# Taking scores of a symmetric product from kept exponentials turned by PE

**Trace summary.** The page is one execution under the profiler, slowest core; times in us unless marked ns, Lnnn a source line. Parts: engine busy times, 40 slices in busy tenths (PEclk is TensorE's granted clock), DMA queues, the critical chain, the costliest instruction groups (busy, mean ns, idle before and its releaser), DMA issues.

```text
span 481.0 us, 8977 instructions
## 1 busy us (share of the span) xinstructions
PE 468.9 (97%) x3551; PEld 308.1 (64%) x3551; DVE 382.1 (79%) x600; ACT 319.5 (66%) x375; POOL 60.3 (13%) x75
## 2 busy tenths in 40 slices
PE   7889999999999999999999999999999999999995
PEld 7556676766767676666767676676764444444484
DVE  4899999999999999999999999999974043221363
ACT  5989887989798898979888897988862000000000
POOL 5811010110110020020102002000100000000011
PEclk9999999999999999999999999999999999999998
DMA  8999999999999999979995997950052000111102
GB/s 199 93 119 116 120 108 110 108 127 180 92 129 152 113 120 147 112 99 94 159 159 45 152 105 116 94 123 22 0 175 75 15 23 24 43 44 45 44 24 65
DMA packets 101530, 46.78 MB, mean 97 GB/s; under 512 B 69376, under 2 KB 98944, under 8 KB 101504
## 3 DMA queue, kind: packets, MB, share of 16 engines
q0 software_dynamic: 20064, 16.78, 42.8%
q1 hardware_dynamic: 81152, 29.63, 30.9%
q10 hardware_dynamic: 288, 0.07, 0.1%
HBM read 73.99 MB, written 22.81 MB: 201 GB/s over the span
## 4 chain that ended last, share of the span: by engine, by line
PE 90%; DVE 4%; DMA 4%; issue 1%; POOL 0%; POOLq 0%; SPq 0%; DVEq 0%
PE psum L1002 23%; PE psum L1062 22%; PE psum L1006 12%; PE psum L981 11%; PE psum L980 11%; PE psum L979 11%; DVE E L715 1%; DMA adjT<-adj_bytes 1%; DMA adjT<-in_x 1%; DMA adj_bytes<-in_adj 1%; DVE el L723 1%; PE psum L1078 1%; DMA uT<-x_parts 1%; DVE uT L595 1%; DVE xaug L787 1%
## 5 line engine op out<-in xcount | busy, mean ns | idle before, releaser
L1002 PE MATMUL psum<-xaug,eh 128*128 128x257 f16 x1024 | 184.7, 274 | 2.1 <-DVE uT L595 1.6
L473 ACT ACTIVATE E<-psum,sc 128x1024 f32<-128x1024 f32 x128 | 154.4, 1206 | 36.5 <-PE psum L981 35.5
L1006 PE MATMUL psum<-xaug,el 128*128 128x129 f16 x1024 | 175.7, 221 | 0.0
L715 DVE SCALAR_TENSOR_TENSOR E<-E,adjT 128x1024 f32<-128x1024 f32 x128 | 156.1, 1219 | 10.0 <-ACT E L473 9.1
L723 DVE SCALAR_TENSOR_TENSOR el<-E,eh 128x1024 f16<-128x1024 f32 x128 | 155.7, 1217 | 0.0
L482 ACT ACTIVATE eh<-E 128x1024 f16<-128x1024 f32 x128 | 134.6, 1051 | 3.8 <-DVE E L715 3.4
L1002 PEld LDWEIGHTS psum<-xaug,eh 128*128 128x128 f16 x1024 | 99.4, 98 | 28.5 <-DVE el L723 2.2
L1062 PE MATMUL psum<-adjT,uT 128*128 128x512 fp8e4 (+1 forms) x576 | 112.3, 355 | 0.5 <-DMA uT<-x_parts 0.5
L1006 PEld LDWEIGHTS psum<-xaug,el 128*128 128x128 f16 x1024 | 100.3, 98 | 14.0
L979 PE MATMUL psum<-uT 128*128 (+1 forms) x256 | 97.1, 379 | 0.0
L980 PE MATMUL psum<-uT 128*128 (+1 forms) x256 | 97.0, 379 | 0.0
(11 more groups left out here) (83 smaller groups left out, 187.2 us busy)
## 6 DMA issues: line engine op xcount, KB each, us to landing
adj_bytes<-in_adj POOLq DMA_DIRECT2D x27, 512.0 KB, 11.4
adj_bytes<-in_adj POOLq DMA_DIRECT2D x9, 256.0 KB, 7.1
x_rows<-x SPq DMA_DIRECT2D x8, 256.0 KB, 3.3
E<-x_rows SPq DMA_DIRECT2D x8, 256.0 KB, 3.0
out<-E SPq DMA_DIRECT2D x16, 128.0 KB, 2.2
x_parts<-x1p SPq DMA_DIRECT2D x7, 256.0 KB, 4.1
adjT<-in_x SPq DMA_DIRECT2D x3, 512.0 KB, 6.8
uT<-x_parts SPq DMA_DIRECT2D x2, 512.0 KB, 5.6
```

Of the source, the lines that this page charges most:

```text
L473: nc.scalar.activation(E[:, m % RING, :, :], S[m % 2], ACT.Exp, bias=col(C_BB), scale=col(C_BS)).then_inc(e_done, 1)
L715: nc.vector.scalar_tensor_tensor(out=e, in0=e, scalar=EPRE, in1=mask_bytes(b, m), op0=ALU.mult, op1=ALU.min).then_inc(masked, 1)
L1002: return nc.tensor.matmul(O[t][:, 0:XC], eh[:, s, a, cols], xaug[:, j, :], start=start, stop=stop)
L1006: return nc.tensor.matmul(O[t][:, 0:D + 1], el[:, s, a, cols], xaug[:, j, 0:D + 1], start=False, stop=False)
```

**Timings so far.**

- time, median of 3 runs: 483.49 us
- span of the profiled execution: 481.0 us
- PE busy: 468.9 us (97%)
- DVE busy: 382.1 us (79%)
- ACT busy: 319.5 us (66%)
- chain that ended last: PE 90%, DVE 4%, DMA 4%
- granted TensorE clock, 20 to 460 us: 1.00
- six products of the scores (L979 to L981): 768, 379 ns each, overlapped
- products of `weigh` (L1002, L1006): 2048, 274 and 221 ns each, overlapped
- exponential (L473) / high part (L482), ACT: 128 each, 1206 / 1051 ns
- mask (L715) / low part (L723), DVE: 128 each, 1219 / 1217 ns

**Computes.**

```python
# x: 4096 x 128, adj: 4096 x 4096 of zeros and ones, the diagonal set
norm2 = jnp.linalg.norm(x, axis=1, keepdims=True)
cos = beta[0] * (x @ x.T) / (norm2 @ norm2.T + 1e-07)
P = jax.nn.softmax(cos + (1.0 - adj) * -1000000000.0, axis=1)
x = layernorm(x + P @ x)
return layernorm(x + adj @ (x @ weight))
```

**Patch.** The scores of rows c against columns b are the transpose of those of rows b against columns c. For 18 combinations (c, b) with c < b the exponentials of block c's two pairs against b's columns are written to a mask slot that is not in use (its mask comes later, or is used up) instead of the ring. In block b the two pairs against c's columns take their scores from there: PE turns them with eight f32 transposes of 128x128 into S, ACT copies S to the ring with the scale, and DVE masks the copy with a minimum alone. The masks of blocks 0, 1 and 2 are overwritten so and loaded again in the second layer, whose blocks go in the order 3 to 7, 0, 1, 2. The loops over blocks on PE and DVE are written out.

```diff
+    KEPT = {(0, 1): (4, 0), (1, 2): (4, 0), (0, 2): (4, 1), (0, 3): (5, 0), (1, 3): (5, 1), (1, 4): (6, 0), (2, 4): (6, 1),
+            (2, 3): (0, 0), (2, 5): (0, 1), (3, 4): (0, 0), (3, 5): (1, 0), (3, 6): (1, 1), (4, 5): (0, 0), (4, 6): (2, 0),
+            (4, 7): (2, 1), (5, 6): (0, 1), (5, 7): (0, 0), (6, 7): (1, 0)}
+    AGAIN = (0, 1, 2)
+    SECOND = (3, 4, 5, 6, 7, 0, 1, 2)
+    def turned(b, m):
+        return m // 2 < b and (m // 2, b) in KEPT
+    def kept(b, m):
+        return m // 2 > b and (b, m // 2) in KEPT
...
+        def kept_rows(c, b):
+            slot, half = KEPT[c, b]
+            rows = adjT[:, slot, half * NP // 2:(half + 1) * NP // 2, :].rearrange("p c i -> p (c i)")
+            return rows.bitcast(F32).rearrange("p (u a i) -> p u a i", u=2, a=2)
+        def unmasked(b, m):
+            return kept_rows(b, m // 2)[:, m % 2, :, :] if kept(b, m) else E[:, m % RING, :, :]
+        def turned_view(t):
+            return t.rearrange("p u (f q) -> p u f q", q=P)
+        def turned_mask(b, m):
+            return adjT[:, b, m, :].bitcast(U8).rearrange("p (u q f) -> p u f q", u=2, f=4)
+        def weigh_cols(t, b, m, a, i_tile):
+            if turned(b, m):
+                part = i_tile % 2 * 2 + a
+                return t[:, m % RING, i_tile // 2, part * P:(part + 1) * P]
+            return t[:, m % RING, a, i_tile // 2 * HB + i_tile % 2:(i_tile // 2 + 1) * HB:2]
...
             def exp_pair(b, m):
                 n = b * NP + m
                 act.wait_ge(s_filled, n + 1)
-
-                act.wait_ge(scaled, (n + 1) * small + 1)
-                if later(b) or m >= RING:
+                if turned(b, m):
                     act.wait_ge(lo_done, n - RING + 1)
-                nc.scalar.activation(E[:, m % RING, :, :], S[m % 2], ACT.Exp,
+                    nc.scalar.activation(E[:, m % RING, :, :], S[m % 2], ACT.Copy, scale=EPRE).then_inc(e_done, 1)
+                    return
+
+                act.wait_ge(scaled, (computed[n] + 1) * small + 1)
+                if kept(b, m):
+                    slot, half = KEPT[b, m // 2]
+                    if slot == NB - 2:
+                        act.wait_ge(uT_filled, UG)
+                    if slot in AGAIN:
+                        act.wait_ge(masked, (slot + 1) * NP)
+                    for done in sorted(pairs_turned(slot, half, b))[-1:]:
+                        act.wait_ge(s_filled, done)
+                elif later(b) or m >= RING:
+                    act.wait_ge(lo_done, n - RING + 1)
+                nc.scalar.activation(unmasked(b, m), S[m % 2], ACT.Exp,
                                      bias=col(C_BB), scale=col(C_BS)).then_inc(e_done, 1)
...
                 e = E[:, m % RING, :, :]
-                nc.vector.scalar_tensor_tensor(out=e, in0=e, scalar=EPRE, in1=mask_bytes(b, m), op0=ALU.mult,
-                                               op1=ALU.min).then_inc(masked, 1)
+                if kept(b, m) and n >= RING:
+                    dve.wait_ge(lo_done, n - RING + 1)
+                if turned(b, m):
+                    nc.vector.tensor_tensor(turned_view(e), turned_view(e), turned_mask(b, m),
+                                            ALU.min).then_inc(masked, 1)
+                else:
+                    nc.vector.scalar_tensor_tensor(out=e, in0=unmasked(b, m), scalar=EPRE, in1=mask_bytes(b, m),
+                                                   op0=ALU.mult, op1=ALU.min).then_inc(masked, 1)
...
             def scores(b, m):
                 n = b * NP + m
-                if later(b) or m >= 2:
+                if n > 1:
                     pe.wait_ge(e_done, n - 1)
+                if turned(b, m):
+                    c = m // 2
+                    pe.wait_ge(e_done, c * NP + 2 * b + 2)
+                    rows = kept_rows(c, b)
+                    for u in range(2):
+                        for r in range(2):
+                            for a in range(2):
+                                start = m % 2 * HB + a
+                                part = (2 * r + a) * P
+                                last = nc.tensor.transpose(S[m % 2][:, u, part:part + P],
+                                                           rows[:, u, r, start:start + HB - a:2], ident[:, :])
+                    last.then_inc(s_filled, 1)
+                    return
...
+            def load_again(b):
+                for c in range(MP):
+                    part = slice(c * NP // MP, (c + 1) * NP // MP)
+                    sp.dma_start_transpose(adjT[:, b, part, :],
+                                           adj8_v[b, :, c * PW:(c + 1) * PW].bitcast(U16)).then_inc(again_in[b], 16)
...
             for r in range(NB - 1):
+                if r < len(AGAIN):
+                    load_again(AGAIN[r])
                 sp.wait_ge(y_done, r + 1)
```

More of the change, by code:

```diff
@@ L54, in resnorm_graph_kernel, with turned_by, pairs_turned @@
     assert D == P and NP % RING == 0
+    KEPT = {(0, 1): (4, 0), (1, 2): (4, 0), (0, 2): (4, 1), (0, 3): (5, 0), (1, 3): (5, 1), (1, 4): (6, 0), (2, 4): (6, 1),
[7 more added lines that the diff above has]
+        return m // 2 > b and (b, m // 2) in KEPT
+    computed = [0]
+    for n in range(NPAIR):
+        computed.append(computed[-1] + (not turned(n // NP, n % NP)))
+    def turned_by(c, b):
+        return b * NP + 2 * c + 2
+    def pairs_turned(slot, half, before):
+        return [turned_by(c, b) for (c, b), place in KEPT.items() if place == (slot, half) and c < before]
     with ExitStack() as ctx:
@@ L138, in resnorm_graph_kernel @@
         first_in = [sem(f"first_in{f}") for f in range(len(FIRST))]
+        again_in = {r: sem(f"again_in{r}") for r in AGAIN}
         xres_in = sem("xres_in")
@@ L227, in last_block @@
         def last_block(b):
-            return isinstance(b, int) and b == NB - 1
+            return b == NB - 1
         def later(b):
-            return not isinstance(b, int) or b > 0
+            return b > 0
         def x1_parts(b):
@@ L286, in load_mask @@
                     sp.wait_ge(uT_filled, UG)
+                for done in sorted(sum((pairs_turned(b, half, b) for half in range(2)), []))[-1:]:
+                    sp.wait_ge(s_filled, done)
                 if b == NB - 1:
@@ L340, in load_x1 @@
             def load_x1(r):
-                sp.dma_start(stage[:, r % 2, :, 0:D], x1_v[r]).then_inc(x1_in[r % 2], 16)
+                sp.dma_start(stage[:, r % 2, :, 0:D], x1_v[SECOND[r]]).then_inc(x1_in[r % 2], 16)
+            def load_again(b):
[3 more added lines that the diff above has]
+                                           adj8_v[b, :, c * PW:(c + 1) * PW].bitcast(U16)).then_inc(again_in[b], 16)
             def y_rows(r, t):
@@ L348, in _ @@
             for r in range(NB - 1):
+                if r < len(AGAIN):
+                    load_again(AGAIN[r])
                 sp.wait_ge(y_done, r + 1)
                 for g in range(HT):
-                    sp.dma_start(out_v[r][:, g, :].rearrange("p (a d) -> p a d", a=2),
+                    sp.dma_start(out_v[SECOND[r]][:, g, :].rearrange("p (a d) -> p a d", a=2),
                                  y_rows(r, slice(2 * g, 2 * g + 2))).then_inc(y_stored[r % 2], 16)
@@ L357, in _ @@
                 sp.wait_ge(y_done, NB + half)
-                sp.dma_start(out_v[NB - 1][:, half, :].rearrange("p (a d) -> p a d", a=2),
+                sp.dma_start(out_v[SECOND[NB - 1]][:, half, :].rearrange("p (a d) -> p a d", a=2),
                              y_rows(NB - 1, slice(half * HT, (half + 1) * HT))).then_inc(y_half_stored, 16)
@@ L538, in _ @@
                     exp_pair(b, m)
-                    split_hi(b, m - 1)
+                    split_hi(*((b, m - 1) if m else (b - 1, NP - 1)))
                     if m in (11, 12, 13):
@@ L543, in _ @@
                         split_x1_hi(b - 1)
-            split_hi(NB, -1)
+            split_hi(NB - 1, NP - 1)
             read_out(NB - 1)
@@ L659, in spread_norms @@
                 if later(b):
-                    dve.wait_ge(fix, 16 * NP * b)
+                    dve.wait_ge(fix, 16 * computed[NP * b])
                 nc.vector.tensor_copy(q_cols[:, :], q[:, bass.ds(b * IT, IT)]).then_inc(norms, 1)
@@ L672, in add_small_term @@
                 n = b * NP + m
+                ne = computed[n]
                 dve.wait_ge(s_filled, n + 1)
@@ L679, in add_small_term @@
                     for half in range(2):
-                        base = 16 * n + 8 * a + 4 * half
+                        base = 16 * ne + 8 * a + 4 * half
                         part = slice(half * HB, (half + 1) * HB)
@@ L695, in add_small_term @@
                             done.then_inc(half_scaled, 1)
-                            dve.wait_ge(half_scaled, 2 * n + a + 1)
+                            dve.wait_ge(half_scaled, 2 * ne + a + 1)
                         elif a == 1:
@@ L707, in mask_pair @@
                             dve.wait_ge(first_in[f], 16)
```

(38 more changed lines are left out.)

**Outcome.** Faster: a run takes 1.6% less time than it did.

The changed kernel takes 476.41 us (476.17 to 477.68, four executions) against 483.3 us, 6.9 us less. The ratio of the two is given as 0.9843 with the 95% interval 0.9801 to 0.9885, so 1.6% faster (1.4% by the medians alone).

A forecast was written before the change was run, and what follows sets the result against it. PE was taken to set the first layer's pace narrowly, with DVE's 8.9 us of idle capping the gain. Some 0.9 us in each of five blocks and 1 us in the first two make 5.5 us: 478 us, between 473.5 and 484.

The forecast's parts named there:

- DVE as the next limit: First layer: PE sets the pace narrowly; after the change DVE ends last, gain at most DVE's 8.9 us idle.
- The size of PE's saving: Turned pairs: eight transposes of 0.87 us for six products of 1.3 us free 0.43 us a pair, 15 us in all.
- the way to a slower time: Turned pairs: transposes of every second f32 column at 0.25 us each, 2.0 us a pair, kernel about 505 us.
- the cap: First layer: gain limited by DVE's idle before its masks, 8.9 us from 60 to 340 us.
- ACT unchanged: First layer: ACT still moves 128x1024 out of PSUM, so its cost was estimated unchanged.
- How the gain spreads over the blocks: First layer: 1 us in blocks 1 and 2 together, some 0.9 us in each of five others, 5.5 us.
- 2.6 us of freed PE time: First layer, the five blocks after 1 and 2: freed PE time covers DVE's 1.3 us of idle a block.
- The second layer: Masks loaded again there, with DMA nearly idle, arrive well ahead of use; nothing of it reaches the end.

**Why the prediction was right in the total and off in its terms.**

**The main cause.** The kernel is 6.9 us faster (483.3 to 476.41 us) because PE (TensorE), which set the pace of the first layer, has 36 pairs in which eight transposes of 0.125 us stand for six products of 0.215 us: 1.0 us for 1.3. That is some 10 us less of PE, of which the 6.9 reached the end. With two transposes more in each of these pairs the kernel took 480.49 us, against 476.0 with eight and 482.85 with none turned: 0.25 us of PE a pair was worth 4.5 of 6.85 us, with everything else unchanged. Written-out loops alone gave 482.85 us, no gain (ratio 0.998, 0.9953 to 1.0008).

**DVE as the next limit: right, in part of each block.** The prediction said that DVE (VectorE) would end last and that the gain could not pass DVE's idle, about 9 us. From 60 to 340 us DVE idles 9.15 us before and 5.51 after. With half of each turned pair's mask left out the kernel took 472.06 us, 10.8 us below the 482.85 us with no pair turned, as much as PE saves (the second layer then starts 10.45 us earlier, 36 x 0.29); with the whole mask it took 476.0. So DVE keeps back 3.9 us of PE's saving. DVE does not end last throughout: the chain that ended last is still PE by 63% and DVE by 14%, and PE by 90% in the kernel with half of the mask.

**The size of PE's saving: 40 to 50% too large.** The prediction took 0.87 us for eight transposes, from eight near the kernel's start, and so 0.43 us a pair and 15 us in all. In place they take 1.01 us (194.75 to 195.76 us of the changed kernel), so 0.28 to 0.30 us a pair and 10 to 10.8 us. What it named as the way to a slower time, dearer transposes of every second column, is the direction of the miss, at 0.125 us each and far from 0.25; that the stride is the reason no run shows. (Its figure for that case, about 505 us, does not follow from its terms: 25 us on 483.5 make 508.) The wrong size did little harm to the total, since the cap was taken from DVE and not from PE.

**ACT unchanged: wrong, and small.** The prediction held ACT (ScalarE) to cost the same. The copy of a turned pair takes 1026 ns where the exponential takes 1205. The Trainium skill, page ScalarE: Activation LUTs, section What ACT_TABLE_LOAD costs, states that an ACTIVATE with immediate scale and bias takes 186 ns + 0.833 ns an element and that each pointer operand adds about 93 ns. An estimate from that page gives the copy, with an immediate scale, 1039 ns, and the exponential, with scale and bias by pointer, 186 more; this case's trace agrees to within 2%, 1026 and 1205 ns, 179 apart. ACT was waiting for PE before the change (35 us of idle before its exponentials from 60 to 340 us), so little of it can reach the end: with ten transposes in a turned pair, the copy as short as ever, 2.4 us of gain were left, PE itself still saved 1.8 to 3.6 us, and ACT had no share in the chain that ended last. How much the shorter copy is worth by itself was not measured.

**How the gain spreads over the blocks: the sum came out, the terms did not.** Predicted were 1 us in blocks 1 and 2 together and 0.9 us in each of the other five, 5.5 us. Measured from one block's row sum to the next, with the 0.56 us before the first: 0.56, 0.29, 1.49, 0.78, 0.71, 0.62, 0.63 and 1.16 us. The first two can't be read apart: the time of the first row sum is 69.01 and 69.71 us in two kernels that turn no pair before it, and the 0.29 holds the pause of 1.08 us, most likely a wait for a mask still on its way. That the total came near 5.5 us is partly luck, since intervals above and below 0.9 us make it up. The step that failed is that 2.6 us of freed PE time would cover a block's idle wherever it was freed. It depends on where the turned pairs lie. With only pairs 0 to 3 and 10 to 13 turned, where DVE had waited, 18 pairs were worth 5.7 us, 0.28 to 0.31 us each, about what PE saves; with only pairs 4 to 9 turned, where DVE has row work in nearly every pair and had no idle, 18 pairs were worth 2.6 us. With these alone the four blocks in the middle took 41.53 us each, whether 2, 4 or 6 of their pairs were turned, at most 0.63 us less than with none. The changed kernel's trace shows why: in block 5 DVE needs 2.66 to 2.80 us for each of these pairs, PE 2.35. So the relief in this stretch is worth up to 0.63 us a block, and the rest of it is spent waiting. That this is a lead that PE carries out of the stretch is argued, not shown: the code has two score buffers and PE may not fill one before ACT has read it, which would bound such a lead, but with a third buffer it was not tried. The second interval, whose four turned pairs are pairs 3 and 0 to 2, gave more than predicted; the fifth and sixth, with pairs 4 to 9 and 6 to 11, gave less, and what DVE still idles there (0.27 us three times from 234 to 276 us) is at pairs that are not turned.

**The second layer: right.** From the last row sum to the end it is 119.72 us before and 119.76 after, with three masks loaded again in between.

**Reading PE's busy time.** The Trainium skill, page Perfetto Trace Analysis, section Identifying the Most-Contended Engine, says that the busy share of matmuls is not a good measure of how close a kernel is to roofline, because pipelined instructions look smaller in the trace. That the share misleads this case's traces bear out, though here it shows too little slack and not too much: with the whole mask and plain loads PE has 1.5 us of idle from 60 to 340 us, while the kernel with half of the mask, with the same products, is 3.3 us shorter over the six full blocks. PE's slack was seen in the distance of starts.

**What to carry to other kernels.**

Where two engines are within some per cent of each other, the worth of relieving the first is the idle of the second, and it is to be counted by the stretch in which it lies: relief placed where the second engine is full buys little (here at most 0.63 us a block, for four pairs' relief or for six; that buffers set the bound was not tested). Place the cheaper variant where the next engine waits. To see whether a saving came through, relieve the next engine in an experiment: 472.06 against 476.0 us told what was still held back.

**What the runs showed of the chip.**

- Eight f32 transposes of 128x128, each of every second column, take 1.01 us between products; eight of plain rows near the start took 0.87.
- A minimum of f32 with mask bytes four apart takes 1213 ns for 1024 elements, the scale-and-minimum with bytes two apart 1220.
- ACT out of PSUM, 1024 elements: 1026 ns with a constant scale, 1205 with scale and bias from SBUF.
- Three masks of 2 MB by transposing loads in the second layer, in which PE streams without a stop, cost it nothing (0.04 us).
